# First attention: V evicted by ScalarE, the eighth score group moved to the last step, maxima added behind the scores

## The diff under test

Three things are done together. The evictions of V move from VectorE's program to ScalarE's, with the same shapes and, for V2, a wait for `weigh(b, 4)`. The score groups S4 to S7 of the next batch each move one place later in TensorE's order, so that one group stands ahead of each step and S7 comes behind T6 and `weigh(b, 5)`; `ROUND`, which hands out the banks, moves with them. Within a transposed step the scores come first and the matmul that adds the maxima comes last, so that T0 waits for `shift` only behind its scores.

```diff
--- before.py
+++ after.py
@@ -286,7 +286,7 @@
 
 
         OPENING = in_order("K0 K1 S0 K2 S1 K3 S2 V0 S3 V1 S4 S5 V2 S6 S7 K0 M0")
-        ROUND = in_order("T0 K1 S0 V3 T1 K2 S1 T2 K3 S2 T3 V0 S3 S4 T4 K0 S5 S6 T5 V1 S7 T6 V2 M0")
+        ROUND = in_order("T0 K1 S0 V3 T1 K2 S1 T2 K3 S2 T3 V0 S3 T4 K0 S4 S5 T5 V1 S6 T6 S7 V2 M0")
         assert len(ROUND) % 3 == 0
 
         def batch_of(kind, n, b):
@@ -408,22 +408,20 @@
                 h, cs = c % 2, chunks(d)
                 w, n = width(cs[0]), len(cs)
                 bank = [claim("T", d, u, c) for u in range(2)]
+                for k in cs:
+                    for m in range(2):
+                        for j in range(4):
+                            rows, at = slice(32 * j, 32 * j + 32), (2 * (k % 2) + m) * P
+                            mmul(ps[0:w, bank[j // 2] + j % 2, at:at + P], kT[rows, h, m, k * P:k * P + w],
+                                 qbd[rows, h, m].rearrange("p e t -> p (e t)"), start=(k == cs[0] and m == 0), stop=False,
+                                 skip_group_check=True)
                 if d == 0:
                     pe.wait_ge(t_sb, 2 * c + 2)
                 for j in range(4):
                     rows = slice(32 * j, 32 * j + 32)
                     mmul(ps[0:w, bank[j // 2] + j % 2, 0:2 * n * P], ones_of[rows, 0:w],
                          shift[rows, h].rearrange("p m t -> p (m t)").unsqueeze(1).broadcast_to([32, n, 2 * P]),
-                         start=True, stop=False, skip_group_check=True)
-                for k in cs:
-                    for m in range(2):
-                        for j in range(4):
-                            rows, at = slice(32 * j, 32 * j + 32), (2 * (k % 2) + m) * P
-                            mm = mmul(ps[0:w, bank[j // 2] + j % 2, at:at + P], kT[rows, h, m, k * P:k * P + w],
-                                      qbd[rows, h, m].rearrange("p e t -> p (e t)"), start=False, stop=True,
-                                      skip_group_check=True)
-                            if k == cs[-1] and m == 1:
-                                mm.then_inc(st_ps[j // 2], 1)
+                         start=False, stop=True, skip_group_check=True).then_inc(st_ps[j // 2], 1)
 
             def weigh(c, d):
                 h, par = c % 2, (c + d) % 2
@@ -510,28 +508,27 @@
                     values(b + 1, 0)
                     scores(b + 1, 3)
                 weigh(b, 2)
-                if more:
-                    scores(b + 1, 4)
                 scoresT(b, 4)
                 if more2:
                     keys(b + 2, 0)
                 if more:
-                    scores(b + 1, 5)
+                    scores(b + 1, 4)
                 weigh(b, 3)
                 if more:
-                    scores(b + 1, 6)
+                    scores(b + 1, 5)
                 if b and b % 2 == 0:
                     project(b // 2 - 1)
                 scoresT(b, 5)
                 if more:
                     values(b + 1, 1)
-                    scores(b + 1, 7)
+                    scores(b + 1, 6)
                 weigh(b, 4)
                 scoresT(b, 6)
+                weigh(b, 5)
                 if more:
+                    scores(b + 1, 7)
                     values(b + 1, 2)
                     turn_max(b + 1)
-                weigh(b, 5)
             weigh(B - 1, 6)
             denominators(B - 1)
             project(TILES - 1)
@@ -566,6 +563,20 @@
                 for m in range(2):
                     a_.activation(shift[:, h, m, :], ps[:, bank, 0:P], ACT.Copy, scale=row_mask[:, m:m + 1]).then_inc(t_sb, 1)
 
+            def values(c, g, bank):
+                act.wait_ge(v_ps, 4 * c + g + 1)
+                if g < 2:
+                    a_.activation(v1[:, 4 * g:4 * g + 4, :, 0:16],
+                                  ps[:, bank:bank + 2, :].rearrange("p b (c h d) -> p (b c) h d", c=2, h=16),
+                                  ACT.Copy).then_inc(v_sb, 1)
+                elif g == 2:
+                    a_.activation(v1[:, 8:10, :, 0:16], ps[:, bank:bank + 2, 0:D].rearrange("p b (h d) -> p b h d", h=16),
+                                  ACT.Copy).then_inc(v_sb, 1)
+                else:
+                    a_.activation(v1[:, 10:12, :, 0:16], ps[:, bank, :].rearrange("p (c h d) -> p c h d", c=2, h=16), ACT.Copy)
+                    a_.activation(v1[0:KLAST, KC - 1, :, 0:16], ps[0:KLAST, bank + 1, 0:D].rearrange("p (h d) -> p h d", h=16),
+                                  ACT.Copy).then_inc(v_sb, 1)
+
             def outputs(c, h):
                 act.wait_ge(pv_done, 28 * c + 28)
                 a_.activation(own[:], ps[:, 6 + h, 0:4 * T], ACT.Copy).then_inc(own_ready, 1)
@@ -576,6 +587,8 @@
             a_.activation(bo_all[:], ps[:, BIAS, 0:D], ACT.Copy).then_inc(bo_ready, 1)
             for n in (2, 3):
                 keys(0, 0, n, banks("K", n, 0, opening=1))
+            for g in range(3):
+                values(0, g, banks("V", g, 0, opening=1))
             keys(1, 1, 0, banks("K", 0, 0, opening=2))
             shifts(0, 0, banks("M", 0, 0, opening=1))
             for i in tiles(act):
@@ -596,11 +609,19 @@
                             if not (first and h == 1):
                                 act.wait_ge(den_step, 2 * b - 2)
                             outputs(b - 1, hn)
+                        if d == 0:
+                            values(b, 3, banks("V", 3, 0))
+                        if d == 3 and more:
+                            values(b + 1, 0, banks("V", 0, 0))
+                        if d == 5 and more:
+                            values(b + 1, 1, banks("V", 1, 0))
                         if d == 4 and more2:
                             keys(b + 2, h, 0, banks("K", 0, 0))
                         if d == 5 and not before:
                             filt.waves(act)
                     if more:
+                        act.wait_ge(pv_done, 28 * b + 20)
+                        values(b + 1, 2, banks("V", 2, 0))
                         shifts(b + 1, hn, banks("M", 0, 0))
             act.wait_ge(den_step, 2 * B - 2)
             outputs(B - 1, 1)
@@ -641,19 +662,6 @@
                 v.tensor_reduce(nmax[:].rearrange("p (j r) -> p r j", r=32)[:, 0:2, :],
                                 part_max[:].rearrange("p n m j -> p m j n"), AX.X, ALU.min).then_inc(max_ready, 1)
 
-            def values(c, g, bank):
-                dve.wait_ge(v_ps, 4 * c + g + 1)
-                if g < 2:
-                    v.tensor_copy(v1[:, 4 * g:4 * g + 4, :, 0:16],
-                                  ps[:, bank:bank + 2, :].rearrange("p b (c h d) -> p (b c) h d", c=2, h=16)).then_inc(v_sb, 1)
-                elif g == 2:
-                    v.tensor_copy(v1[:, 8:10, :, 0:16],
-                                  ps[:, bank:bank + 2, 0:D].rearrange("p b (h d) -> p b h d", h=16)).then_inc(v_sb, 1)
-                else:
-                    v.tensor_copy(v1[:, 10:12, :, 0:16], ps[:, bank, :].rearrange("p (c h d) -> p c h d", c=2, h=16))
-                    v.tensor_copy(v1[0:KLAST, KC - 1, :, 0:16],
-                                  ps[0:KLAST, bank + 1, 0:D].rearrange("p (h d) -> p h d", h=16)).then_inc(v_sb, 1)
-
             def divide(c, h):
                 dve.wait_ge(den_ps, c + 1)
                 v.reciprocal(rden[:], ps[:, 6 + h, 4 * T:8 * T]).then_inc(den_step, 1)
@@ -674,8 +682,6 @@
                     if n == 7:
                         dve.wait_ge(ones_made, 2)
                         combine(0)
-                elif kind == "V":
-                    values(0, n, banks("V", n, 0, opening=1))
             dve.wait_ge(q_sb, 4)
             dve.wait_ge(bo_added, 1)
 
@@ -691,9 +697,6 @@
                         dve.wait_ge(e_done, 14 * b)
                         spread(bn, hn)
                     top(0)
-                    if before:
-                        dve.wait_ge(pv_done, 28 * b)
-                    values(b, 3, banks("V", 3, 0))
                     if not before:
                         filt.angles(dve, 0)
                     top(1)
@@ -704,9 +707,6 @@
                         filt.angles(dve, 1)
                     if first and h == 1:
                         filt.gains(dve, 1)
-                    if more:
-                        dve.wait_ge(pv_done, 28 * b + 8)
-                        values(bn, 0, banks("V", 0, 0))
                     top(3)
                     top(4)
                     if not before:
@@ -721,18 +721,12 @@
                         filt.gains(dve, 0)
                     if first and h == 1:
                         filt.gains(dve, 3)
-                    if more:
-                        dve.wait_ge(pv_done, 28 * b + 16)
-                        values(bn, 1, banks("V", 1, 0))
                     top(7)
                     if more:
                         dve.wait_ge(t_ps, bn)
                         combine(bn)
                     if first and h == 1:
                         filt.gains(dve, 4)
```

(3 more changed lines are left out.)

## What the kernel has to compute

```python
q = layernorm(x) @ Wq + bq                  # 16 x 64 x 256
k = ctx_768 @ Wk + bk                       # 16 x 1601 x 256
v = ctx_768 @ Wv + bv                       # 16 x 1601 x 256
# per batch and head, 16 channels each:
p = softmax(q @ k.T / sqrt(16))             # over the 1601 rows
x = x + concat_heads(p @ v) @ Wo + bo
```

## The kernel as it stood

| what | value |
|---|---|
| median of 3 runs | 2615.2 us |
| lowest, highest | 2607.33, 2628.66 us |
| the profiled execution, its span | 2628.81 us, 2627.1 us |
| mean granted TensorE clock | 0.924 |
| PE busy | 2272.3 us (86%) |
| DVE busy | 1478.0 us (56%) |
| ACT busy | 932.1 us (35%) |
| `part_max` on VectorE (L636), x256 | 241.5 us busy, 985 ns each |
| exponentials on ScalarE (L561), x224 | 223.5 us busy, 1048 ns each |
| V's four-chunk eviction on VectorE (L647), x32 | 39.2 us busy, 1225 ns each |

### Its profile

One profiled execution on the slowest core, in us unless ns is written; L12 is line 12 of the kernel. 1 busy time (PEld: TensorE's weight loads), 2 busy tenths in 40 slices (PEclk: granted clock), 3 DMA queues, 4 the chain that ended last, 5 costly groups with the idle time before them and its releaser, 6 DMA issues. The chain is left out here.

```text
span 2627.1 us, 61953 instructions
## 1 busy us (share of the span) xinstructions
PE 2272.3 (86%) x26586; PEld 1551.3 (59%) x26586; DVE 1478.0 (56%) x2604; ACT 932.1 (35%) x1474; POOL 568.7 (22%) x590
## 2 busy tenths in 40 slices
PE   7999999999999797997888888869768588988698
PEld 3555555655556454554555555545444488888587
DVE  4445444444343335443999999947446577765500
ACT  2433333333333311113555555532216134443121
POOL 1059400000000000000233322250022356552300
PEclk9999999999999867999899999979889689999799
DMA  3101110111110000112332222110000222222040
GB/s 91 52 27 27 45 34 27 27 52 27 27 27 2 25 0 25 36 42 72 87 94 76 76 76 76 58 55 0 1 25 18 37 46 44 38 40 70 32 160 17
DMA packets 137521, 117.80 MB, mean 45 GB/s; under 512 B 110424, under 2 KB 121709, under 8 KB 132558
## 3 DMA queue, kind: packets, MB, share of 16 engines
q1 hardware_dynamic: 132942, 114.10, 16.1%
q10 hardware_dynamic: 4352, 0.26, 0.1%
HBM read 106.98 MB, written 7.34 MB: 44 GB/s over the span
## 5 line engine op out<-in xcount | busy, mean ns | idle before, releaser
L636 DVE TENSOR_REDUCE xa_part_max<-psum 128x2 f32<-128x802 f32 (+1 forms) x256 | 241.5, 985 | 275.3 <-PE psum L404 275.3
L561 ACT ACTIVATE xa_probT<-psum,zero_column 128x1024 f32<-128x1024 f32 (+1 forms) x224 | 223.5, 1048 | 462.3 <-PE psum L422 462.3
L1366 POOL TENSOR_TENSOR tk_exp_all<-tk_exp_all,tk_exp_left 128x577 f32<-128x577 f32 x64 | 120.9, 1889 | 355.4 <-ACT tk_exp_left L1487 355.4
L1534 DVE MAX8 tk_top<-tk_left 128x8 f32<-128x1601 f32 x96 | 175.1, 1824 | 4.1
L1536 DVE MATCH_REPLACE8 tk_left<-tk_top,tk_left 128x1601 f32<-128x1601 f32 x96 | 173.9, 1811 | 0.0
L1439 PE MATMUL psum<-tk_ctx,tk_attnT 128*128 128x192 f32 (+1 forms) x832 | 148.2, 337 | 15.1 <-ACT tk_attnT L1493 14.2
L1419 PE MATMUL psum<-tk_ctxT,tk_qwt 97*128 97x512 f32 (+1 forms) x256 | 127.4, 582 | 37.2 <-ACT tk_ctxT L1509 35.6
L415 PE MATMUL psum<-xa_shift,xa_ones_of 32*128 32x512 f32 (+1 forms) x896 | 120.4, 605 | 40.6 <-DVE xa_part_max L636 35.4
L1439 PEld LDWEIGHTS psum<-tk_ctx,tk_attnT 128*128 128x128 f32 (+1 forms) x832 | 139.4, 196 | 21.9 <-ACT tk_attnT L1493 21.5
L422 PEld LDWEIGHTS psum<-xa_qbd,xa_kT 32*128 32x128 f32 (+1 forms) x3328 | 116.2, 184 | 42.0 <-issue 40.9
L404 PE MATMUL psum<-xa_kT,xa_qbd 32*128 32x401 f32 (+1 forms) x1024 | 123.3, 548 | 14.1 <-DVE xa_part_max L636 11.7
(11 more groups left out here) (485 smaller groups left out, 4412.2 us busy)
## 6 DMA issues: line engine op xcount, KB each, us to landing
tk_ctx<-in_ctx SPq DMA_DIRECT2D x16, 1248.0 KB, 5.4
tk_ctxT<-in_ctxT SPq DMA_DIRECT2D x16, 1200.8 KB
ec_w<-in_ec_w SPq DMA_DIRECT2D x16, 1024.0 KB, 6.8
xa_ctx<-in_ctxT SPq DMA_DIRECT2D x16, 800.5 KB, 5.1
xa_ctx<-in_ctxT SPq DMA_DIRECT2D x32, 400.2 KB, 7.0
m_gate_up<-in_m_gate_up SPq DMA_DIRECT2D x17, 256.0 KB, 2.6
m_down<-in_m_down SPq DMA_DIRECT2D x17, 128.0 KB, 2.6
ff_w<-in_ff_w SPq DMA_DIRECT2D x2, 1024.0 KB
```

Source lines behind the costliest of these rows:

```text
L561: a_.activation(probT[0:w, par, u, :, 0:n], ps[0:w, at:at + 2, 0:n], ACT.Exp, bias=core.zero[0:w, :]).then_inc(e_done, 1)
L636: v.tensor_reduce(part_max[:, n, m, 2 * u:2 * u + 2], ps[:, bank[u]:bank[u] + 2, 0:z - a], AX.X, ALU.max, negate=True).then_inc(max_step, 1)
L1366: nc.gpsimd.tensor_tensor(e_all[:, keys], e_all[:, keys], e_left[:, keys], ALU.subtract).then_inc(a_ready, 1)
L1534: c.step(nc.vector.max(best, src))
```

## On the chip

| kernel | median | runs |
|---|---|---|
| before | 2617.11 us (2607.33 to 2628.66) | 19 |
| after | 2605.69 us (2598.62 to 2621.94) | 19 |

A forecast was written before the change was run, and what follows sets the result against it. TensorE was taken to bound the first attention, roughly the first 850 us. Net 1.2 us times 15 batches is 18 us, plus some 3 us from the opening and first two batches: 2615 - 21 = 2594 us, range 2577 to 2613.

The forecast's parts named there:

- The balance of a steady batch: Per batch, 1.9 us of TensorE's waits saved, about 0.7 us paid before the transpose; net 1.2 us times 15, 18 us.
- The wait of one transposed step goes: Ahead of the fourth step, 1.17 us late after V's copy: about 0.4 + 1.2 us saved; the sixth's 1.2 us stays.
- The shift hides behind the first step's scores: At a batch's start, the shift on ScalarE is covered by the first step's scores, since maxima are added last; no size given.
- The opening and the first two batches give 3 us more: At the stage's start, where VectorE also does the filter's work, some 3 us more were to be gained.
- ScalarE's longer queue as the danger: Late exponentials and shift stall each batch's end 2.5 us instead of 0.7, losing 0.6 per batch: 2624 us; slower had 0.07.

## Review

### Where the prediction held and where it failed

The measured gain is about 10 us (ratio 0.9962, interval 0.9945 to 0.998), the predicted one was 21. **The main cause of the gain** is that TensorE waits less for VectorE's maxima in every steady batch: 1.04 us less, 52.00 to 50.96 and 51.32 to 50.28 us. **The main cause of the shortfall** is the first two batches, which got longer by 3.05 and 1.99 us.

- *The balance of a steady batch: 1.9 us saved, 0.7 paid, 1.2 net.* Right in mechanism and a little large. The waits before the scores and steps went from 3.48 to 1.84 us in a batch without a projection, 1.64 saved; the wait of the transpose for the eighth group's maxima, new, is 0.55. That leaves 1.09 us, and the batches show 1.04. Over the 13 later batches it makes 13.5 us, where 15.6 were forecast.
- *The wait of one transposed step goes, that of the next, 1.2 us in batches without a projection, stays.* So it was: 1.17 to 0.17 us for the first (T4), 1.17 and 1.17 for the second (T5). But the cause given for the first, the copy of V that held VectorE, was the smaller part: with V alone moved to ScalarE, T4 still waited 1.17 us, and with the rest of the change and V left on VectorE, 0.40. Most of the wait came from two score groups back to back ahead of it.
- *The shift hides behind the first step's scores.* Right, and without it most of the net is lost, as the new order took away the product with V that had covered the shift before: with the old order inside a step put back, that step waits 0.81 us in each batch, steady batches take 51.77 and 51.10 us, and the ratio is 0.9984.
- *The opening and the first two batches give 3 us more, as VectorE also does the filter's work there.* This step failed. Counted with their share of the steady gain, these batches were to give about 5 us, and the profiled execution shows 5 lost; that is nearly the whole miss. I read it as "VectorE is fuller there, so relief is worth more there" and did not ask where in VectorE's program that work stands. It stands between the maxima of the fifth group (S4) and the sixth (S5), in both kernels. Before, a whole transposed step and a K product separated the fifth group's scores from the sixth's, 4.4 us of cover (in the first batch the step, T4, began at 87.74, S5 at 92.13 us). Now only one product with V does, about 1.1 us. So 0.9 us of side work in the first batch and 1.9 in the second arrive at TensorE, as waits of 1.70 and 2.80 us ahead of the step T5 instead of 1.17. Behind both waits T5 took 3.4 to 3.5 us instead of 1.97: the granted clock was 0.75 to 0.91 in those stretches of 5 us. On ScalarE the eviction of V1 now stands ahead of the filter's sines and their two table loads, and these ahead of the last step's exponentials; the eighth group's scores, moved behind that step, wait 1.41 us for a bank that those exponentials free.
- *The run behind this.* With the filter's work moved into slots that still have cover, on VectorE and on ScalarE, and nothing else touched, the two batches take 50.98 and 50.61 us and the kernel 2594.68 us (ratio 0.9918, 0.989 to 0.9945). Against the kernel before (51.54 and 51.66 us) that is 1.6 us won in the two, less than their share of the steady gain (2.1) and not 3 us more: even with the side work out of the way, no run shows the extra relief. That the time lands on the forecast of 2594 is therefore luck; between the first and the last transpose that run is 16 us shorter than the kernel before, where 21 were forecast for the whole.
- *ScalarE's longer queue as the danger.* In steady batches it has room: with only V moved to it they fell by 0.33 us and TensorE waited for no exponentials; 0.15 us were lost as the shift came later. In the first batch the danger came true once, with the 1.41 us above; with V back on VectorE and the rest of the change kept, that wait was not there. That last kernel took 2616.39 against 2616.79 us, since VectorE then copies V2 behind the combine and the first step waits 0.43 us for it.

Account of the stage between the first and the last transpose, from the profiled executions: 5.04 us lost in the first two batches, 15.85 won in the other 13, 10.8 in all. Of the 15.85, 13.5 are 13 times 1.04 us; the rest is mainly two batches of the execution before that themselves ran some microseconds at a lower clock (53.62 and 53.54 us). Without that rest the stage gained 8.5 us, beside 8.7 between the lowest times of the two kernels. About 3 of the 5.04 us lost are the lower clock behind the two waits, which did not come behind the same waits in every kernel (below).

### What to carry to other kernels

When score groups or other producers change places, look up what the consumer does between them, side work of the first iterations included: its cover is the distance between two neighbours on the producer's side, and an order that is better in steady state may take just that away. A wait moved to the end of a loop body is worth moving only with something to hide it, here the scores that no longer need the shift first. Parts of such a change need not add up: a batch won 0.33 us with V moved alone, 0.12 with the new order and the maxima last but V left in place, 0.23 with V and the new order but the maxima first, and 1.04 with all three, because whatever is left out leaves a wait in place.

### What the hardware showed

In the first batch of the changed kernel the granted clock fell to a mean of 0.91 and 0.75 in two stretches of 5 us around a step of 3.51 us, so for a part of them to its lower level, 1.2 of 2.4 GHz; TensorE had been idle for 1.70 us just before. Such a step costs about 1.5 us more than the wait itself. Not every such wait is followed by it. Between the first and the last transpose, the profiled executions of the six kernels have thirteen waits of TensorE of 1.70 us or more: 1.70 and 2.80 us in the first two batches of the three kernels with the new order and the filter's work in its old place, 2.35 us ahead of a score group in the last batch of all six, and 1.73 us in the kernel with V back on VectorE. Around seven of them stretches of 5 us show a lower clock (0.69 to 0.96), around six 1.00 throughout; with the maxima first, for instance, the wait of 1.70 us was followed by 0.69 and that of 2.80 us by 1.00. Elsewhere between the two transposes the clock fell once, around an ordinary wait of 1.17 us in the kernel before (0.81 and 0.85; that batch took 53.62 instead of 52.00 us). What decides it no run shows. "TensorE: Matmul & The Clock Gate" of the Trainium skill, "What's actually happening", says that the clock is gated by how busy the engine has been recently; the falls behind long waits agree with that, the one behind an ordinary wait is not explained by these rows.

There, too, the table load ahead of the sines took 1.28 us, and the sine began 0.02 us behind its end (102.84 to 102.86 us). "ScalarE: Activation LUTs" of the Trainium skill, "What ACT_TABLE_LOAD costs", gives about 1283 ns for the load, which the trace confirms, and a drain of about 1380 ns with it, which does not appear here: the eviction of V ended at 101.54 us and the load began at 101.56.

The Trainium skill's page "TensorE: Matmul & The Clock Gate" also says, under "Architectural detail: the array is 16× 32×32, not 1× 128×128", that VectorE's and ScalarE's queues are strictly first in, first out. This case agrees for VectorE: in that batch the maxima of S5 began behind the filter's three instructions, 1.52 us after their scores (91.17 to 92.69), where a later batch has 0.99 (452.69 to 453.68).
